# Attention stage on unscaled centred rows: the normalisation moved out of the data and into small factors

**Profile.** One profiled execution on the slowest core, in us unless ns is written; L12 is line 12 of the kernel. 1 busy time (PEld: TensorE's weight loads), 2 busy tenths in 40 slices (PEclk: granted clock), 3 DMA queues, 4 the chain that ended last, 5 costly groups with the idle time before them and its releaser, 6 DMA issues. The chain is left out here.

```text
span 1176.9 us, 16310 instructions
## 1 busy us (share of the span) xinstructions
PE 1071.9 (91%) x5930; PEld 911.0 (77%) x5930; DVE 720.8 (61%) x1502; ACT 536.9 (46%) x1052; POOL 354.5 (30%) x309
## 2 busy tenths in 40 slices
PE   6897799999999999999999979989998957889885
PEld 5676678878878878888878867878786447888885
DVE  6635563573473573573473565382555679999994
ACT  3375433343343343343342434232343655687776
POOL 2100100130140140140130040030270927888995
PEclk9999899999999999999999999999999977899998
DMA  8010000010010010010011001010101600000002
GB/s 271 1 36 1 19 1 1 18 36 0 6 48 0 0 53 0 0 53 0 0 47 43 0 28 45 1 37 18 36 19 36 217 34 1 2 19 18 19 19 72
DMA packets 34700, 36.91 MB, mean 31 GB/s; under 512 B 1325, under 2 KB 29018, under 8 KB 34650
## 3 DMA queue, kind: packets, MB, share of 16 engines
q1 hardware_dynamic: 34528, 36.25, 9.6%
q10 hardware_dynamic: 90, 0.02, 0.0%
q0 software_dynamic: 32, 0.00, 0.0%
HBM read 27.88 MB, written 8.39 MB: 31 GB/s over the span
## 5 line engine op out<-in xcount | busy, mean ns | idle before, releaser
L801 ACT ACTIVATE gate<-PS,cols 128x256 f32<-128x256 f32 (+2 forms) x312 | 155.6, 565 | 201.4 <-PE PS L94 190.0
L1888 POOL TENSOR_TENSOR VT<-VT,PENT 128x1024 f32<-128x1024 f32 x61 | 129.6, 2154 | 12.4 <-DVE VT L2038 12.4
L92 PE MATMUL PS<-XSh,WIh 128*128 128x256 f32 (+2 forms) x312 | 116.5, 373 | 16.9 <-DVE XSl L850 7.6
L2295 PE MATMUL PS<-wh,VT 128*128 128x129 f32 x1024 | 125.0, 282 | 6.3 <-DVE xr L2053 5.0
L860 DVE TENSOR_TENSOR IG<-gate 128x256 f32<-128x256 f32 (+2 forms) x48 | 24.0, 499 | 171.9 <-ACT gate L801 171.9
L2295 PEld LDWEIGHTS PS<-wh,VT 128*128 128x128 f32 x1024 | 122.1, 199 | 7.3 <-issue 5.3
L92 PE MATMUL PS<-ATh,N0h 128*128 128x512 f32 x320 | 127.0, 397 | 0.0
L597 POOL TENSOR_SCALAR VE<-MV 128x8 f32<-128x8 f32 x16 | 6.9, 432 | 396.0 <-DVE MV L539 396.0
L93 PE MATMUL PS<-ATl,N0h 128*128 128x512 f32 x320 | 125.0, 391 | 0.0
L94 PE MATMUL PS<-ATh,N0l 128*128 128x512 f32 x320 | 124.8, 390 | 0.0
L92 PE MATMUL PS<-ATh,N1h 128*128 128x512 f32 x256 | 105.7, 413 | 2.1 <-DVE N1l L887 1.7
(11 more groups left out here) (266 smaller groups left out, 2392.2 us busy)
## 6 DMA issues: line engine op xcount, KB each, us to landing
NAT<-in_adj_dram SPq DMA_DIRECT2D x8, 512.0 KB, 7.7
XL<-in_x_dram SPq DMA_DIRECT2D x8, 512.0 KB, 4.1
x_dram<-Z SPq DMA_DIRECT2D x8, 512.0 KB, 3.0
XA<-x_dram SPq DMA_DIRECT2D x8, 512.0 KB, 4.2
XN<-in_x_dram SPq DMA_DIRECT2D x7, 512.0 KB, 3.6
out_dram<-xo SPq DMA_DIRECT2D x7, 512.0 KB, 3.2
XL<-x_dram SPq DMA_DIRECT2D x4, 512.0 KB, 4.0
Z<-x_dram SPq DMA_DIRECT2D x4, 512.0 KB, 3.4
```

Source lines behind the costliest of these rows:

```text
L92: nc.tensor.matmul(out_ap, lh, rh, start=start, stop=False, skip_group_check=True)
L801: nc.scalar.activation(gates[g][:, 0:n], PS[:, g, 0:n], ACT.Tanh if g == GATE_G else ACT.Sigmoid, bias=col(C_LSTM + 4 * (p - 1) + g)).then ...
L1888: nc.gpsimd.tensor_tensor(V[j], V[j], PENT[:, j, :], ALU.add).then_inc(m_ok.sem, 1)
L2295: mm = nc.tensor.matmul(att(t), V[j][:, t * P:(t + 1) * P], WH[b % NW][:, j, :], start=(j == 0 and t % 3 == 0), stop=(j == NT - 1), skip_g ...
```

**Old kernel.**

- time, median of 3: 1181.97 us (1177.2 to 1182.33)
- profiled execution, its own time: 1178.76 us
- its span: 1176.9 us
- mean granted PE clock: 0.964
- busy: PE, DVE, ACT, POOL: 91%, 61%, 46%, 30%
- first `maximum` on DVE: 966.38 us
- first `score` on DVE: 979.50 us
- last `mask` ends on POOL, on DVE: 1155.02 us, 1157.25 us
- last eight `sums` on PE: 1148.71 us, for 16.17 us

**Task.**

```python
def _layernorm(x, axis=-1, eps=1e-05):
    m = jnp.mean(x, axis=axis, keepdims=True)
    v = jnp.var(x, axis=axis, keepdims=True)
    return (x - m) / jnp.sqrt(v + eps)

def _L3_gnn_ref(h, adj_matrix, W, a):          # ALPHA = 0.2
    Wh = jnp.einsum('bnf,fo->bno', h, W)
    a1, a2 = (a[:Fout, 0], a[Fout:, 0])
    s1 = Wh @ a1
    s2 = Wh @ a2
    e = s1[:, :, None] + s2[:, None, :]
    e = jnp.where(e >= 0, e, ALPHA * e)
    e = jnp.where(adj_matrix[None] == 0, -jnp.inf, e)
    attention = jax.nn.softmax(e, axis=-1)
    return jnp.einsum('bij,bjo->bio', attention, Wh)
...
x = _layernorm(x + _L2_gnn_ref(x, ...), axis=-1)
x = _layernorm(x + _L3_gnn_ref(x, adj, L3_gnn_W, L3_gnn_a), axis=-1)
```

**Patch.** The rows of layer 2 are no longer normalised before they are used. `back` becomes a product with the matrix CM (identity minus 1/128), so that what is added to the residual has its mean taken out; the residual has none, being normalised already. DVE's statistics and the scaling pass disappear. ACT takes the mean square of the unscaled rows, POOL makes the factor RS3 from it, and RS3 enters in small places: as a factor on the attention terms, which DVE now reads from PSUM and multiplies (`row_terms`), as a logarithm in the bias of the exponential, and as its inverse in the column of WH that was 1 before (`inverse_scale`). The epsilon term of the output norm gets one more POOL operation. One `mask` of the last batch goes from DVE to POOL, and the calls of all engines in the stage are put in a new order. The diff, cut:

```diff
-            def front_scale(b, h):
-                fshift.reach(act, b)
+            def front_squares(b, h):
+                y_ok.reach(act, b, h + 1)
+                fsq.reach(act, b if h else b - 1, 1 if h else 2)
                 for t in range(4 * h, 4 * h + 4):
-                    ins = nc.scalar.activation(XA[:, b, t, :], XA[:, b, t, :], ACT.Identity,
-                                               bias=SH3[:, b % 2, t:t + 1], scale=RS3[:, b % 2, t:t + 1])
-                ins.then_inc(x3_ok.sem, 1 if b else 2)
+                    ins = nc.scalar.activation(SQJ[:, t % 4, :], XA[:, b, t, :], ACT.Square, scale=1.0 / math.sqrt(D),
+                                               accum_out=MS3[:, b, t:t + 1])
+                ins.then_inc(fsq.sem, 1)
+
+            def log_scale(b):
+                fpow.reach(act, b, 2)
+                nc.scalar.activation(LR3[:, b, :], RS3[:, b, :], ACT.Ln).then_inc(ln_ok.sem, 1)
...
@@ gpsimd
             def front_power(b):
-                x3_ok.reach(pool, b - 2)
...
-                nc.gpsimd.tensor_scalar(ve, var, LN_EPS, None, ALU.add).then_inc(fpow.sem, 1)
-                nc.gpsimd.tensor_scalar(sh, mean, -1.0, None, ALU.mult).then_inc(fpow.sem, 1)
-                fpow.reach(pool, b, 2)
-                nc.gpsimd.tensor_tensor(rs, ve, neg_half[:, :], ALU.pow).then_inc(fpow.sem, 1)
-                fpow.reach(pool, b, 3)
-                nc.gpsimd.tensor_tensor(sh, sh, rs, ALU.mult).then_inc(fshift.sem, 1)
+                ve = VE3[:, b, :]
+                fsq.reach(pool, b)
+                nc.gpsimd.tensor_scalar(ve, MS3[:, b, :], LN_EPS, None, ALU.add).then_inc(fpow.sem, 1)
+                fpow.reach(pool, b, 1)
+                nc.gpsimd.tensor_tensor(RS3[:, b, :], ve, neg_half[:, :], ALU.pow).then_inc(fpow.sem, 1)
+
+            def inverse_scale(b):
+                fpow.reach(pool, b, 2)
+                att_pe.reach(pool, b - NW)
+                nc.gpsimd.tensor_tensor(WH[b % NW][:, :, D], VE3[:, b, :], RS3[:, b, :], ALU.mult).then_inc(inv_ok.sem, 1)
...
             def out_power(b):
...
-                nc.gpsimd.tensor_tensor(ve, OV3[:, b % 2, :], SUM2[:, b % 2, :], ALU.add).then_inc(opow.sem, 1)
+                nc.gpsimd.tensor_tensor(ve, SUM2[:, b % 2, :], VE3[:, b, :], ALU.mult).then_inc(opow.sem, 1)
+                opow.reach(pool, b, 1)
+                nc.gpsimd.tensor_tensor(ve, ve, OV3[:, b % 2, :], ALU.add).then_inc(opow.sem, 1)
...
             def rows(b):
...
+                ln_ok.reach(pool, b)
+                nc.gpsimd.tensor_tensor(SC[:, b % 2, 1, :], SC[:, b % 2, 1, :], LR3[:, b, :], ALU.add).then_inc(sc_ok.sem, 1)
@@ vector
-            def front_stats(b):
-                y_ok.reach(dve, b)
-                fshift.reach(dve, b - 2)
-                for t in range(NT):
-                    ins = nc.vector.bn_stats(ST3[:, b % 2, t, :], XA[:, b, t, :])
-                ins.then_inc(fst.sem, 1)
-                fst.reach(dve, b)
-                for t in range(NT):
-                    ins = nc.vector.bn_aggr(MV3[:, b % 2, t, :], ST3[:, b % 2, t, :])
-                ins.then_inc(fvar.sem, 1)
+            def row_terms(b):
+                wh_pe.reach(dve, b)
+                fpow.reach(dve, b, 2)
...
+                for b0, b1, n in PARTS:      # three parts
...
+                    nc.vector.tensor_tensor(S12[:, b % 2, t0:t1, :].rearrange("p (b n) s -> p b n s", b=b1 - b0),
+                                            o[:, :, :, D:D + 2], r, ALU.mult).then_inc(s_ok.sem, 1)
...
-    LAST_ON_DVE = (3, 5, 7)
+    LAST_ON_DVE = (5, 7)
@@ tensor
             def back(b, h, free=None):
...
-                transposes(FRONT_BANKS[b][h], [Z3[b % 2][:, columns(t)] for t in part(h)]).then_inc(zt_pe.sem, 1)
+                for t in part(h):
+                    mm = nc.tensor.matmul(PS[:, FRONT_BANKS[b][h], columns(t % 4)], Z3[b % 2][:, columns(t)], CM[:, :],
+                                          start=True, stop=True, skip_group_check=True)
+                mm.then_inc(zt_pe.sem, 1)

             def forth(b, h, free=None):
-                if (b, h) == (0, 1):
-                    pe.wait_ge(x3_dve, 1)
-                else:
-                    x3_ok.reach(pe, b, h + 1)
+                y_ok.reach(pe, b, h + 1)
...
@@ the order on PE, its beginning
             back(2, 1, free=(y_ok, 2, 1))
+            forth(0, 0)
             back(3, 0, free=(y_ok, 2, 2))
-            forth(0, 0)
+            forth(0, 1)
             back(3, 1, free=(y_ok, 3, 1))
-            forth(0, 1)
             forth(1, 0)
             linear(0, 0, free=(y_ok, 3, 2))
             linear(0, 1)
             forth(1, 1)
             spread_s2(0)
...
@@ the order on DVE, its beginning
             features(0, 1)
-            front_stats(2)
-            front_stats(3)
+            row_terms(0)
             maximum(0, 0)
             maximum(0, 1)
             maximum(0, 2)
+            row_terms(1)
             maximum(0, 3)
...
             maximum(1, 2)
+            maximum(1, 3)
             score(0, 0)
-            maximum(1, 3)
             score(0, 1)
```

More of the change, by code:

```diff
@@ L1548, in program @@
         SC = sb(l3, "SC", [P, 2, 2, NT])
[L1549 to L1552, removed]
+        SUM2 = sb(l3, "SUM2", [P, 2, NT])
+        CM = sb(l3, "CM", [P, P])
+        SQJ = sb(l3, "SQJ", [P, 4, D], BF16)
+        MS3, VE3, RS3, LR3 = (sb(l3, n, [P, B, NT]) for n in ("MS3", "VE3", "RS3", "LR3"))
+        SUMR = sb(l3, "SUMR", [P, 2, NT])
         OV3, OVE3, ORS3 = (sb(l3, n, [P, 2, NT]) for n in ("OV3", "OVE3", "ORS3"))
@@ L1624, in features, with features_taken @@
                 nc.scalar.activation(F3[b % 2][:, halves[h]], PS[:, FRONT_BANKS[b][h], :], ACT.Copy).then_inc(f_ok.sem, 1 if b else 2)
-            def row_terms(b):
-                wh_pe.reach(act, b)
+            def features_taken(b):
+                s_ok.reach(act, b)
                 att_pe.reach(act, b - NW)
[L1629 to L1638, removed]
                 for b0, b1, n in PARTS:
@@ L1687, in _ @@
             normal(2)
+            front_squares(0, 0)
             normal(3)
-            front_scale(0, 0)
-            front_scale(1, 0)
+            front_squares(0, 1)
             features(0, 0)
-            front_scale(1, 1)
-            row_terms(0)
-            features_taken(0)
-            features(1, 0)
-            features(1, 1)
-            slopes(0, 0)
[L1698 to L1702, removed]
+            normal(4)
+            front_squares(1, 0)
+            front_squares(1, 1)
+            features(1, 0)
+            front_squares(2, 0)
+            features(1, 1)
+            features_taken(0)
+            front_squares(2, 1)
+            front_squares(3, 0)
+            features_taken(1)
+            front_squares(3, 1)
+            features(2, 0)
+            log_scale(0)
+            features(2, 1)
+            slopes(0, 0)
             slopes(0, 1)
@@ L1705, in _ @@
             slopes(1, 1)
-            normal(5)
+            log_scale(1)
             exponential(0, 0)
             exponential(0, 1)
-            features(2, 1)
             exponential(0, 2)
-            front_scale(3, 0)
-            taken(2)
+            normal(5)
+            front_squares(4, 0)
+            features_taken(2)
             exponential(0, 3)
-            normal(6)
+            front_squares(4, 1)
+            slopes(2, 0)
+            log_scale(2)
             exponential(0, 4)
             exponential(0, 5)
+            log_scale(3)
+            features(3, 0)
             exponential(0, 6)
-            slopes(2, 0)
-            front_scale(3, 1)
+            features(3, 1)
+            features(4, 0)
+            exponential(0, 7)
             slopes(2, 1)
[L1721 to L1726, removed]
+            front_squares(5, 0)
             exponential(1, 0)
+            exponential(1, 1)
+            features_taken(3)
             features(4, 1)
-            taken(3)
-            exponential(1, 1)
-            squares(0)
+            normal(6)
+            log_scale(4)
             exponential(1, 2)
             exponential(1, 3)
+            features(5, 0)
+            exponential(1, 4)
+            features(5, 1)
+            front_squares(5, 1)
+            exponential(1, 5)
+            slopes(3, 0)
+            exponential(1, 6)
+            exponential(1, 7)
+            row_squares(0)
+            exponential(2, 0)
+            slopes(3, 1)
+            front_squares(6, 0)
+            squares(0)
             normal(7)
[L1735 to L1738, removed]
+            exponential(2, 1)
+            front_squares(6, 1)
+            features_taken(4)
             out_scale(0, 0)
[L1740 to L1747, removed]
             exponential(2, 2)
-            out_scale(0, 1)
             exponential(2, 3)
@@ L1770, in _ @@
-            row_squares(2)
[L1771 to L1777, removed]
+            log_scale(5)
+            features(6, 0)
+            exponential(2, 5)
+            squares(1)
```

(243 more changed lines are left out.)

145 lines of the change are left out of this document (62 added, 83 removed).

**After the run.** Run time went down by 0.85%.

| | before | after |
|---|---|---|
| median, same chip | 1182.25 us | 1170.6 us (1168.72 to 1172.37) |
| ratio, 95% interval | | 0.9915 [0.9894, 0.9936] |
| profiled span | 1176.9 us | 1168.6 us |
| stage, from the last batch norm factor to the end | 230.7 us | 220.9 us |

The last row leaves out a scatter of 1 to 3 us in the moment at which the stage begins (946.2 to 949.0 us over all the kernels here, whose code ahead of it is the same but for one small POOL operation). I take it as the span less the start of the last small DVE operation of the batch norm: 1176.9 - 946.17 and 1168.6 - 947.69.

A forecast was written before the change was run, and what follows sets the result against it. DVE was taken to set the pace after the first maximum, with POOL and PE nearly as full; 7.5 - 1.5 - 1.5 = 4.5 us, perhaps 6 with the new order, gave 1182 to about 1176 us, range 1169 to 1184.

The forecast's parts named there:

- DVE sets the pace behind the first maximum: Stage after the first maximum: DVE limits, busy 39.25 of 40 us; savings count only until POOL or PE takes over.
- DVE gets 7.5 us less there: DVE behind the first maximum: loses 8.9 us of statistics and a 2.1 us mask, gains 3.5 us of row_terms.
- the term of the row terms: DVE behind the first maximum: seven times row_terms, some 0.5 us each, add 3.5 us.
- The mask: Last batch: one mask leaves DVE, saving it 2.1 us, and costs POOL 2.15 us.
- The first maximum comes 1.5 us later: Start of the stage: 5 us more PE time for centring products, less 3.5 us from the shorter chain.
- The 3.5 us for the chain: Before the first maximum: no statistics, power or scaling before the second transpose gives back 3.5 us.
- the 5 us: PE before the first maximum: eight halves of full centring products at clock 0.67 cost 5 us more.
- POOL's added work: POOL: one more mask, 2.15 us, and some 2 us of small operations, mostly absorbed by score waits; charged 1.5 us.
- The new order gives perhaps another 1.5 us: Whole stage: the new order of calls might raise the gain from 4.5 us to perhaps 6 us.
- ACT has room: ACT in the stage: it can take the added squares, since they replace the scaling; no cost charged.
- Slower, 1189 us: Opposite case: PE late at half clock, POOL's tail full, late batches 0.5 us longer; slower by over 0.5%: chance 0.07.

The follow-up runs named there:

- the better placed version: The changed operations in the old order of calls, with front_power of batches 3 to 7 one to three masks later on POOL: 1183.17 us, ratio 1.0022.

**Why the prediction was right, and which terms were mis-sized.**

The time fell into the stated range, 1.6 us above its lower end, and the gain was about twice the 4.5 to 6 us of the forecast: 11.6 us by the medians (1182.25 to 1170.6 us), 7.6 to 12.5 us by the interval of the ratio. The direction and the mechanism were right; two terms were mis-sized, both on the same side.

The main cause of the gain is that DVE, which is full from the first maximum on (39.25 of 40 us from 960 us), no longer takes the statistics. With the statistics of only four batches (8.9 us) put back on DVE, and all else as changed, the kernel took 1180.97 us where the kernel before took 1179.98 us. For the changed operations the new order, or some other than the old, is a condition: in the old order, with the new calls put in at two sets of places, they took 1187.85 us and 1183.17 us, where the kernel before took 1179.98 and 1180.28 us.

- *DVE sets the pace behind the first maximum, until the next engine is full.* Right. The four batches of statistics put back (8.9 us) made the stage 9.5 us longer. The other way round, the kernel before with statistics of one tile in eight took 1172.4 us against 1179.98 us. The next limit came too: from the emptying of the fourth batch's accumulators to the end the changed kernel takes 90.0 us instead of 86.2, with POOL on the chain that ended last until 1113.71 us.
- *DVE gets 7.5 us less there: 8.9 of statistics and 2.1 of a mask, less 3.5 for the row terms.* Right in kind; the term of the row terms was mis-sized. It was taken as three operations and 0.5 us a batch, as the comment in the diff says. The list of parts has two entries, and the two operations move DVE on by 0.15 us (969.53 to 969.68 us in the timeline). Seven batches of them cost 1.0 us and not 3.5, so DVE gets 10.0 us less. The mask was worth what was charged: with it back on DVE the stage took 2.2 us more.
- *The first maximum comes 1.5 us later: 5 us for the full centring products at the low clock, less 3.5 for the shorter chain.* This is the step that missed, in size and in sign. It comes 1.8 us earlier, 18.4 us after the stage's start instead of 20.2. With transposes in place of the products it came after 15.8 us. So the shorter chain gives 4.4 us and the products take 2.6. The 3.5 us for the chain was near: with the statistics alone made light, in the kernel before, the first maximum came after 16.7 us. What was mis-sized is the 5 us. The products were charged at a granted clock of 0.67 throughout; in fact the clock was 0.51 (1.2 GHz for nearly all of the stretch) from 948 to 953 us and 1.00 (2.4 GHz) from 953 to 973 us, so that about the first sixteen of 64 records ran slowly.
- *POOL's added work is mostly absorbed, for 1.5 us.* Borne out in kind; no run prices it alone. Its wait for scores fell from 12.4 to 3.6 us while it did one mask more. With 10.0 from DVE and 1.8 at the beginning, the 9.8 us that the stage lost in the two traces leave 2.0 us for this and the rest.
- *The new order gives perhaps another 1.5 us.* This had no row behind it. What the order does is larger and of another kind. The same operations take 13 to 17 us more in the old one, since the factor now comes by way of ACT's squares. POOL waited for them up to 7.4 us between two masks, and in the better placed version DVE was busy for 144.6 us from 960 to 1120 us where the changed kernel's was busy for 154.7. "ACT has room" was true of its busy time (118.3 us of these 160 before, 119.1 us after), but which of ACT's calls stand ahead of the squares is what the old order got wrong.
- *Slower, 1189 us, by a half clock through two batches, a full POOL tail, and half a microsecond more for each late batch.* The time did not come. The clock was high from 953 to 973 us, and POOL's last mask ended 201 us after the stage's start instead of 209. A part of it did: the four batches behind the emptying of the fourth's accumulators took 78.0 us instead of 74.5, 0.9 us more each.

The sum was 4.5 to 6 us for 9.8 in the stage: 2.5 us lay in the row terms and 3.3 us in the first maximum. Against them stands 0.5 us by which the rest was dearer than charged. Both were extra costs set without the row that bears on them, one by a miscounted list; that they erred on the same side is why the time came out near the end of the range.

**What to carry to other kernels.**

Where one engine is full for a stretch, count its calls up to a point that both timelines have; that count gave 11.7 of 11.8 us here up to the emptying of the fourth batch's accumulators, and adding the removed work back gives a clean test. Then look at the stretch behind that point by itself: here another engine, POOL, was on the path there, and the stretch got 3.7 us longer. A change that moves a small factor from one engine to another changes who waits for whom in every hand-made list: ask for each new wait what stands ahead of its producer, since the same operations in the old order were slower than the kernel before. When the masks of a batch are shared between two engines, look at the order in which the consumer takes the tiles: an engine that comes to its masks late should have the tiles taken last. With the mask of tile 3 behind all eight scores on DVE, ACT's exponential waited 3.78 us for it and the stage was 2.2 us longer.

**What the runs showed of the hardware.**

TensorE's clock came up from 1.2 to 2.4 GHz under the centring products and under transposes. Windows of the kernel before, the granted clock third from the end, and PE's rows in its timeline:

```profile
950.50:951.00 0.50, 0.50 (x4) 0.50 (x3) 0.50 (x2) 0.04 (x1) 0.00 (x0) 0.50 0.00 0
951.50:952.00 0.50, 0.17 (x2) 0.00 (x0) 0.50 (x4) 0.50 (x1) 0.00 (x0) 1.00 0.00 0
955.00:961.00 6.00, 4.03 (x19) 3.18 (x17) 4.31 (x20) 3.31 (x9) 3.19 (x6) 0.50 0.01 1
```

```profile
947.32 1.94 PE L125 MATMUL PS<-ident,dinv_row 128*128 128x128 f32 x8 [5.51 <-ACT dinv_row L1611]
949.07 1.97 PE L125 MATMUL PS<-ident,z 128*128 128x128 f32 x8
950.83 0.84 PE L125 MATMUL PS<-ident,dinv_row 128*128 128x128 f32 x4
954.53 0.92 PE L125 MATMUL PS<-ident,dinv_row 128*128 128x128 f32 x4 [2.86 <-DVE XA L1987]
```

In the kernel before, PE made transposes without a gap from 947.32 us, and by 951.50 us the granted clock had risen from 0.50 to 1.00. PE then stood idle for 2.86 us, and from 955 to 961 us the clock was 0.50 again; the 0.67 of the 5 us windows is the mean of both levels. In the changed kernel PE made centring products without a gap from 948.84 us. The clock was 0.50 until 952.5 us and 1.00 from 953 to 973 us, with no gap above 0.94 us up to 968 us. So the low clock from 955 us, which the products were charged at, came in the kernel before with PE's waits for DVE, and the changed kernel has shorter ones. One trace is not explained by this: with transposes in place of the products, PE worked without a gap from 950.10 to 954.67 us, and the clock was 0.50 until 959 us.

The Trainium skill, "TensorE: Matmul & The Clock Gate", section "Part 4: PE-mode transpose", says that the full clock doesn't engage for transposes, which don't count as busy in the same way. The trace of the kernel before does not agree: its clock rose to 1.00 by 951.50 us with nothing but transposes since 947.32 us.

The Trainium skill, "Perfetto Trace Analysis", section "Transposes", advises the transpose rather than a standard matmul for a logical transpose. Here the standard product takes the mean out on the way. In one trace of each kind the stage was 1.7 us longer with it (220.9 against 219.2 us), and the medians, 1170.6 and 1170.3 us, are the same within the noise. With it the 18.2 us of statistics (13.1 + 5.1) leave DVE.
